# Another order of the streamed columns, and half of the weights 256 bytes further, in a two-layer expert kernel

**Trace summary.** How to read it: one execution, slowest core, us unless ns; L and a number is a source line. 1 busy time by engine, 2 the same in 40 slices (tenths; PEclk the granted TensorE clock), 3 DMA queues, 4 the chain that set the end, 5 groups by cost and what they waited for, 6 DMA issues and landing times.

```text
span 2438.3 us, 28109 instructions
## 1 busy us (share of the span) xinstructions
PE 2430.2 (100%) x11396; PEld 2008.7 (82%) x11396; DVE 1451.5 (60%) x2609; ACT 530.7 (22%) x765; POOL 18.7 (1%) x36
## 2 busy tenths in 40 slices
PE   9999999999999999999999999999999999999999
PEld 7888888888888888888888888888888888888887
DVE  8855657565564656647566475655646566465443
ACT  4212212122221222212122121222212222121111
POOL 0000000000000000000000000000000000000000
PEclk9999999999999999999999999999999999999999
DMA  5232122211222113021220222212221131222210
GB/s 188 90 103 83 30 89 87 99 68 52 83 78 93 68 51 134 28 93 68 98 88 30 89 87 99 68 51 78 84 93 68 51 121 41 92 68 75 72 48 26
DMA packets 127682, 189.60 MB, mean 78 GB/s; under 512 B 16064, under 2 KB 81088, under 8 KB 127552
## 3 DMA queue, kind: packets, MB, share of 16 engines
q1 hardware_dynamic: 127408, 187.67, 22.7%
q10 hardware_dynamic: 144, 0.13, 0.0%
HBM read 146.03 MB, written 41.75 MB: 77 GB/s over the span
## 4 chain that ended last, share of the span: by engine, by line
PE 99%; DVE 0%; DMA 0%; SPq 0%; issue 0%; DVEq 0%
PE y_ps L546 16%; PE y_ps L548 16%; PE y_ps L547 16%; PE z_ps L528 16%; PE z_ps L529 16%; PE z_ps L530 16%; PE g_ps L370 1%; PE z_ps L505 1%; DMA x_raw<-in_x 0%; PE z_ps L1015 0%; PE g_ps L343 0%; PE y_ps L559 0%; PE y_ps L558 0%; PE y_ps L557 0%; DVE st L692 0%; DVE x_raw L698 0%
## 5 line engine op out<-in xcount | busy, mean ns | idle before, releaser
L585 DVE SCALAR_TENSOR_TENSOR hid<-z_ps,b_sb,rows 128x512 f32<-128x512 f32 x583 | 434.2, 745 | 630.7 <-PE z_ps L530 529.7
L592 ACT ACTIVATE h_ring<-hid 128x512 fp32r<-128x512 f32 x588 | 371.7, 632 | 1710.4 <-PE y_ps L548 909.4
L546 PE MATMUL y_ps<-h_ring,w_hi 128*128 128x512 f32 x1755 | 682.8, 389 | 0.0
L548 PE MATMUL y_ps<-h_ring,w_hi 128*128 128x512 f32 x1755 | 682.7, 389 | 0.0
L547 PE MATMUL y_ps<-h_ring,w_lo 128*128 128x512 f32 x1755 | 682.7, 389 | 0.0
L528 PE MATMUL z_ps<-x_lo,w_hi 128*128 128x512 f32 x1737 | 677.4, 390 | 0.0
L529 PE MATMUL z_ps<-x_hi,w_lo 128*128 128x512 f32 x1737 | 675.9, 389 | 0.0
L530 PE MATMUL z_ps<-x_hi,w_hi 128*128 128x512 f32 x1737 | 675.7, 389 | 0.0
L596 DVE SCALAR_TENSOR_TENSOR h_ring<-hid,h_ring 128x512 fp32r<-128x512 f32 x588 | 402.3, 684 | 244.5 <-ACT h_ring L592 244.4
L546 PEld LDWEIGHTS y_ps<-h_ring,w_hi 128*128 128x128 f32 x1755 | 329.5, 188 | 68.6 <-issue 0.3
L547 PEld LDWEIGHTS y_ps<-h_ring,w_lo 128*128 128x128 f32 x1755 | 329.5, 188 | 68.3
(11 more groups left out here) (119 smaller groups left out, 404.5 us busy)
## 6 DMA issues: line engine op xcount, KB each, us to landing
rows<-rows_dram SPq DMA_DIRECT2D x47, 1280.0 KB, 8.2
x_raw<-in_x SPq DMA_DIRECT2D x62, 588.0 KB, 5.7
res<-in_x SPq DMA_DIRECT2D x18, 768.0 KB, 5.8
out<-res SPq DMA_DIRECT2D x17, 768.0 KB, 4.3
rows_dram<-staging SPq DMA_DIRECT2D x30, 98.0 KB
staging<-in_w SPq DMA_DIRECT2D x3, 576.0 KB, 10.6
res<-in_x SPq DMA_DIRECT2D x2, 744.0 KB, 5.5
out<-res SPq DMA_DIRECT2D x2, 744.0 KB, 5.0
```

The source lines that it names most:

```text
L546: nc.tensor.matmul(y, w2_hi[:, e, k, ms], low, start=first, stop=False)
L548: ins = nc.tensor.matmul(y, w2_hi[:, e, k, ms], high, start=False, stop=last)
L585: nc.vector.scalar_tensor_tensor(hid[:, q % HIDS], z_ps[:, q % ZB], b1_sb[:, e, k:k + 1], coef, ALU.add, ALU.mult).then_inc(scaled, 1)
L592: nc.scalar.activation(h_row(0, q), hid[:, q % HIDS], ACT.Relu).then_inc(hhi_ready, 1)
```

**Old kernel.**

| what | value |
|---|---|
| time, median of 2 runs | 2439.8 us (2439.4 to 2440.2) |
| profiled execution: time, span of the core | 2440.09 us, 2438.3 us |
| granted TensorE clock, mean | 1.0 |
| PE, matmuls: busy | 2430.2 us (100% of the span), 11396 instructions |
| PEld, weight loads: busy | 2008.7 us (82%) |
| DVE, VectorE: busy | 1451.5 us (60%) |
| ACT, ScalarE: busy | 530.7 us (22%) |
| DMA | 189.60 MB, mean 78 GB/s |

**Reference program.**

```python
x_n = group_norm(x)                                   # 32 groups of channels
scores = softmax(x_flat @ gate_w + gate_b)
top_v, top_i = top_k(scores, 2);  top_w = softmax(top_v)
coef = einsum('ke,kbhw->ebhw', present, wmap)         # coefficients of expert and pixel
hdn = relu(einsum('bchw,edc->ebdhw', x_n, w1) + b1)   # first layer, 384 -> 384
y = einsum('ebdhw,eod->ebohw', hdn, w2) + b2          # second layer, 384 -> 384
return x + einsum('ebohw,ebhw->bohw', y, coef)
```

**Modification.** The matmuls of the steady state read the 512 columns of their moving operand, and write their products, in another order. `in_order` cuts the columns into strands of 128 (4 strands) or 256 (2 strands) and visits the strands in turn, a run of 16 columns in each for the first layer and of 4 in each for the second. Experts 0 and 2 have 4 strands, experts 1 and 3 have 2. The weights of experts 0 and 1 lie in one tensor and those of experts 2 and 3 in a second; between them lies the 256 bytes long `stT`, which had its place elsewhere. `mm1_early`, `mm2_tail` and the very first product keep the plain order.

```diff
+ORDERS = (((4, 16), (4, 4)), ((2, 16), (2, 4)), ((4, 16), (4, 4)), ((2, 16), (2, 4)))
...
-        w1_hi = sb("w1_hi", [P, E, NJ, HID], f32r)
-        w1_lo = sb("w1_lo", [P, E, NJ, HID], f32r)
-        w2_hi = sb("w2_hi", [P, E, NK, C], f32r)
-        w2_lo = sb("w2_lo", [P, E, NK, C], f32r)
+        w_first = sb("w_first", [P, 4, E // 2, NJ, HID], f32r)
+        stT = sb("stT", [P, 2, GROUPS_PER_32, 4])
+        w_second_half = sb("w_second_half", [P, 4, E // 2, NJ, HID], f32r)
+        w1_hi, w1_lo, w2_hi, w2_lo = [
+            [w_first[:, i, 0], w_first[:, i, 1], w_second_half[:, i, 0], w_second_half[:, i, 1]] for i in range(4)]
...
-        stT = sb("stT", [P, 2, GROUPS_PER_32, 4])
...
+        def in_order(ap, e, layer):
+            strands, run = ORDERS[e][layer]
+            return ap.rearrange("p (s a c) -> p a s c", s=strands, c=run)
...
         def mm1(pe, u):
...
-                z = z_ps[:, q % ZB]
+                z = in_order(z_ps[:, q % ZB], e, 0)
...
-                    hi, lo = x_hi[:, t % 2, j], x_lo[:, t % 2, j]
-                    nc.tensor.matmul(z, w1_hi[:, e, j, ks], lo, start=(j == 0), stop=False)
...
+                    hi, lo = [in_order(x[:, t % 2, j], e, 0) for x in (x_hi, x_lo)]
+                    nc.tensor.matmul(z, w1_hi[e][:, j, ks], lo, start=(j == 0), stop=False)
...
         def mm2(pe, u):
...
-                high, low = h_row(0, NK * u + k), h_row(1, NK * u + k)
+                high, low = [in_order(h_row(part, NK * u + k), e, 1) for part in range(2)]
...
-                    y = y_ps[:, m]
+                    y = in_order(y_ps[:, m], e, 1)
```

More of the change, by code:

```diff
@@ L481, in weight_lo @@
             dve.wait_ge(whi_ready[which], e + 1)
-            nc.vector.tensor_tensor(lo[:, e].rearrange("p j d -> p (j d)"), src[e],
-                                    hi[:, e].rearrange("p j d -> p (j d)").bitcast(f32),
+            nc.vector.tensor_tensor(lo[e].rearrange("p j d -> p (j d)"), src[e],
+                                    hi[e].rearrange("p j d -> p (j d)").bitcast(f32),
                                     ALU.subtract).then_inc(ready, 1)
+        def in_order(ap, e, layer):
+            strands, run = ORDERS[e][layer]
+            return ap.rearrange("p (s a c) -> p a s c", s=strands, c=run)
         def mm1_early(pe, u, chunks, terms, counts=False):
@@ L502, in mm1_early @@
                     for j in range(NJ):
-                        w = (w1_hi, w1_lo)[term[0] == "l"][:, u, j, ks]
+                        w = (w1_hi, w1_lo)[term[0] == "l"][u][:, j, ks]
                         x = (x_hi, x_lo)[term[1] == "l"][:, 0, j]
@@ L523, in mm1 @@
                     pe.wait_ge(scaled, q - ZB + 1)
-                z = z_ps[:, q % ZB]
+                z = in_order(z_ps[:, q % ZB], e, 0)
                 ks = slice(k * P, (k + 1) * P)
                 for j in range(NJ):
-                    hi, lo = x_hi[:, t % 2, j], x_lo[:, t % 2, j]
-                    nc.tensor.matmul(z, w1_hi[:, e, j, ks], lo, start=(j == 0), stop=False)
-                    nc.tensor.matmul(z, w1_lo[:, e, j, ks], hi, start=False, stop=False)
-                    ins = nc.tensor.matmul(z, w1_hi[:, e, j, ks], hi, start=False, stop=(j == NJ - 1))
+                    hi, lo = [in_order(x[:, t % 2, j], e, 0) for x in (x_hi, x_lo)]
+                    nc.tensor.matmul(z, w1_hi[e][:, j, ks], lo, start=(j == 0), stop=False)
+                    nc.tensor.matmul(z, w1_lo[e][:, j, ks], hi, start=False, stop=False)
+                    ins = nc.tensor.matmul(z, w1_hi[e][:, j, ks], hi, start=False, stop=(j == NJ - 1))
                 ins.then_inc(z_ready, 1)
@@ L545, in mm2 @@
                         pe.wait_ge(out_ready, t * NJ - NJ + m + 1)
-                    nc.tensor.matmul(y, w2_hi[:, e, k, ms], low, start=first, stop=False)
-                    nc.tensor.matmul(y, w2_lo[:, e, k, ms], high, start=False, stop=False)
-                    ins = nc.tensor.matmul(y, w2_hi[:, e, k, ms], high, start=False, stop=last)
+                    nc.tensor.matmul(y, w2_hi[e][:, k, ms], low, start=first, stop=False)
+                    nc.tensor.matmul(y, w2_lo[e][:, k, ms], high, start=False, stop=False)
+                    ins = nc.tensor.matmul(y, w2_hi[e][:, k, ms], high, start=False, stop=last)
                 ins.then_inc(h_used, 1)
@@ L556, in mm2_tail @@
                     high, low = h_row(0, CHUNKS - NK + k), h_row(1, CHUNKS - NK + k)
-                    nc.tensor.matmul(y_ps[:, m], w2_hi[:, E - 1, k, ms], low, start=False, stop=False)
-                    nc.tensor.matmul(y_ps[:, m], w2_lo[:, E - 1, k, ms], high, start=False, stop=False)
-                    ins = nc.tensor.matmul(y_ps[:, m], w2_hi[:, E - 1, k, ms], high, start=False,
+                    nc.tensor.matmul(y_ps[:, m], w2_hi[E - 1][:, k, ms], low, start=False, stop=False)
+                    nc.tensor.matmul(y_ps[:, m], w2_lo[E - 1][:, k, ms], high, start=False, stop=False)
+                    ins = nc.tensor.matmul(y_ps[:, m], w2_hi[E - 1][:, k, ms], high, start=False,
                                            stop=(k == NK - 1))
@@ L844, in weight_hi @@
                 act.wait_ge(loaded[e], 16)
-                nc.scalar.copy(hi[:, e].rearrange("p j d -> p (j d)"), src[e]).then_inc(whi_ready[which], 1)
+                nc.scalar.copy(hi[e].rearrange("p j d -> p (j d)"), src[e]).then_inc(whi_ready[which], 1)
             weight_hi(0, 0)
@@ L1014, in _ @@
                 for k in range(NK):
-                    nc.tensor.matmul(z_ps[:, k], w1_hi[:, 0, j, k * P:(k + 1) * P], x_hi[:, 0, j],
+                    nc.tensor.matmul(z_ps[:, k], w1_hi[0][:, j, k * P:(k + 1) * P], x_hi[:, 0, j],
                                      start=(j == 0), stop=False)
```

**Outcome.** Change in run time: +9.1%.

| | before | after |
|---|---|---|
| time, median of 2 runs | 2439.8 us | 2661.5 us (2661.11 to 2661.89) |
| ratio, 95% interval | | 1.0909 [1.0891, 1.0927] |
| span | 2438.3 us | 2659.3 us |
| PE busy | 2430.2 us | 2652.1 us (100%) |
| granted clock, mean | 1.0 | 1.0 |

The account below looks back on a forecast made before the run. TensorE was taken as the bound, with only the step between matmul starts counting: 2439.8 us less 90 us (10,476 matmuls times 8.6 ns) gives 2350 us, range 2300 to 2455 in 8 cases of 10.

Parts of the forecast that it names:

- TensorE bounds the kernel: Whole kernel: TensorE carries 99% of the chain of waits, busy 800.00 us of 800 in steady state.
- the 13.4 ns: Both layers' matmul steps: time not spent streaming, beyond 213.3 ns for 512 columns; 140 us over 10,476 matmuls.
- a clash between successive accesses, or between the columns and the next weights: Steady-state matmuls of both layers: held likelier; other orders and places take away two thirds, 8.6 ns each, 90 us.
- a fixed price of changing weights: Steady-state matmuls of both layers: rival in which nothing moves, time within 2%; chance 29%.
- The way to the slower side: Both layers: one cycle lost per strand move, adding 67 and 279 us, ending near 2786 us; slower given 19%.

**Why the prediction was wrong.**

The prediction was 2350 us (2300 to 2455); measured were 2661.5. The main cause of the outcome is the order in which TensorE reads its moving columns from SBUF: cut into 2 or 4 strands that are visited in turn, 16 columns at a time in the first layer and 4 in the second. With the strands in the reads alone, and the products written in plain order, the kernel took 2661.17 us; with the strands in the writes alone 2439.65; with the weights moved and the plain order kept 2439.45, against 2439.55 for the kernel before on the same chip. Each first-layer matmul became longer by 6.2 to 13.6 ns, each second-layer matmul by 23.2 (2 strands) or 40.8 ns (4 strands), and these times the numbers of matmuls are 221.5 of the 221.7 us.

Point by point:

- *TensorE bounds the kernel, and only the distance of successive matmul starts counts.* This held. It has no idle time ahead of its matmuls in either trace, and no other engine came into the chain with as much as 1% (of the six lines that were said to have 389 ns each, one had 390).
- *No instruction or wait is added, so the change acts on the 13.4 ns by which the step of 226.7 ns exceeds the 213.3 that the prediction reckoned for 512 columns at one a cycle of 2.4 GHz, or adds to them.* This held, and the time came by the second way.
- *The 13.4 ns are a clash between successive accesses, or between the columns and the next weights, of which other orders and places take away two thirds (8.6 ns, 90 us).* This is the step that failed. No row showed such a clash; that the loss is 32 cycles in 512 columns, one in 16, is no sign of one. (Two thirds of 13.4 are 8.9 ns, not 8.6; the 94 us that they make would not have changed the outcome.) Moving the weights left the step at 226.7 ns. Loading half as many weights, with loads of 134 to 139 ns in place of 188, gave 230.4. None of the changed kernel's orders stepped below 226.7, and of all orders tried the best was 224.0, in one of the experts that read it. What the 13.4 ns are is still open: with 448 columns the step was 203.1 ns, 16.4 above the 186.7 of the same reckoning, so by this one measurement they are neither a constant of a matmul nor a share of its columns.
- *If it is a fixed price of changing weights, nothing moves.* The rule was too narrow: an order can add to the step whatever the 13.4 ns are, and this one did. Whether there is such a price isn't shown: no run left the weights in place from one matmul to the next.
- *The way to the slower side: one lost cycle for each move to another strand, 67 us in the first layer and 279 in the second, 2786 us.* The direction was this one, and the size too large: 52.8 and 168.7 us were measured, 0.8 and 0.6 of it. A first-layer matmul with 2 strands pays 13.6 ns for 31 moves, which is a cycle each (0.44 ns; a cycle at 2.4 GHz is 0.42), with 4 strands 0.23 ns; the second layer pays 0.18 (2 strands) and 0.32 ns (4 strands) for each of 127 moves. One of four orders agrees with a lost cycle, which may be chance. The chance given to this way, 19%, was too small: no row spoke for the gain either.
- The price isn't one of moves as such. With the same 127 moves, 8 strands 256 bytes apart stepped by 278.4 ns, 4 strands 512 bytes apart by 267.5, and 4 strands 576 bytes apart, with 64 unused bytes behind each, by 226.7. The orders of the one layer cost the same in the other, and with other experts' weights, within some 1 ns, so neither the weights nor the layer sets it in the main. By what rule a sequence of addresses gets its price stays open.

The Trainium skill, "Advanced Engine Details and Errata", section "SBUF Cachelines", says that SBUF has lines of 16 bytes and that accesses within a line run at full performance, with at least two on a line to hide the latency. By it, runs of 4 float32, whole lines if a row starts on one, would cost no more than the plain order, whatever their order. The measured 249.9 and 267.5 ns differ from that, and 226.7 at 576 bytes agrees: which line follows which matters as well. The Trainium skill, "Advanced Engine Details and Errata", section "PSUM Cachelines", says that a pattern that isn't contiguous slows matmuls much, while two consecutive elements should be contiguous; here products written in runs of 4 or 16 elements, with jumps of 128 or 256 columns between, cost nothing (2439.65 us). The Trainium skill, "TensorE: Matmul & The Clock Gate", section "Step-by-step: what each phase is for", says that loading the next weights takes no read bandwidth from the running matmul; half of the weights brought no time back in the plain order here (230.4 ns a step in place of 226.7), which fits, though the steps became uneven with it, 224 to 236 ns.

**What to carry to other kernels.**

When TensorE is the bound and its matmuls already follow each other without idle time, the order in which it reads the moving operand can only be judged by measured steps: here the plain order was the best or within some 1% of it. A move to another strand cost up to 0.44 ns, which added up to 9% over 10,476 matmuls, and three gaps of 64 bytes in a plain read went with 12.9 ns a matmul. A loss that divides evenly by a number of columns is no evidence of a pattern of addresses; give such a reading a chance no better than that of the loss staying or growing. Where a product must land in another order, try that in the write to PSUM, which cost nothing here in runs of 4 and 16, and leave the read contiguous, without gaps.

**What the runs showed of the hardware that had not been expected.**

- The read order of the moving operand has a price from nothing to 51.7 ns on top of 226.7 for a 512-column float32r matmul, which depends on the distance and number of the strands in no simple way (runs of 4: 233.6, 224.0, 246.2, 278.4, 267.5 and 249.9 ns at 32, 64, 128, 256, 512 and 1024 bytes; at 576 bytes 226.7).
- A plain read with three gaps of 64 unused bytes in it stepped by 239.5 ns in place of 226.7, which is 12.9 ns more (from the unrounded steps); the 31 moves of 4 strands of 16 columns 512 bytes apart cost 7.1 ns.
- The step of an order also depends on the matmuls ahead. Behind a unit of another order, the plain order took some ten steps of 225 to 234 ns before it stood at 227.
- A matmul with half of the weights, loaded in 134 to 139 ns in place of 188, stepped no faster in the plain order than one with all of them: 230.4 ns in place of 226.7, and unevenly.
